# A tiled graph layer on one core: ScalarE copies turned parts ahead of the exponential, and first sums ahead of row places

## What was changed

In ScalarE's loop two pairs of calls are exchanged. The copies of the turned parts of tile t+2 are issued ahead of the exponential of tile t-1. The copy of the first group's sums of tile t-2 is issued ahead of the row places of tile t. All waits, operands and counts stay as they are, and no other engine's order is touched.

```diff
             for t in range(FIRST, LAST + 1):
                 q = t + LEAD
+                copy_parts(t + 2)
                 exponents(t - 1)
-                copy_parts(t + 2)
                 part1(q)
                 copy_features(t + 2)
                 copy_forward(t)
+                copy_sums(t - 2, 0)
                 row_places(t)
-                copy_sums(t - 2, 0)
                 copy_maxima(t)
                 end_places(t + 1)
                 select(t + 3)
```

## What the kernel has to compute

```python
w_m = (efeat @ W_msg + b_msg).reshape(E, in_f, -1)
w_a = (efeat @ W_attn + b_attn).reshape(E, in_f, -1)
h_src = feat[src][:, :, None]
e1 = w_m * h_src
e2 = w_a * h_src
seg_max = jax.ops.segment_max(e2, dst, num_segments=N)
ex = jnp.exp(e2 - seg_max[dst])
denom = jax.ops.segment_sum(ex, dst, num_segments=N)
attn = ex / denom[dst]
ft = jax.ops.segment_sum(e1 * attn, dst, num_segments=N)
return ft.sum(axis=1)
```

## Where the time went without the edit

| | |
|---|---|
| runs before: lowest, median, highest | 1624.0, 1625.65, 1627.71 us |
| the profiled execution: its time, its span | 1624.55, 1622.8 us |
| PE busy | 1305.2 us (80%) |
| DVE busy | 1492.2 us (92%) |
| ACT busy | 1021.2 us (63%) |
| POOL busy | 971.9 us (60%) |
| granted TensorE clock, mean | 0.976 |

### Profiler output for the unedited kernel

How to read it: one execution, slowest core, us unless ns; L and a number is a source line. 1 busy time by engine, 2 the same in 40 slices (tenths; PEclk the granted TensorE clock), 3 DMA queues, 4 the chain that set the end, 5 groups by cost and what they waited for, 6 DMA issues and landing times. The chain is left out here.

```text
span 1622.8 us, 20981 instructions
## 1 busy us (share of the span) xinstructions
PE 1305.2 (80%) x5657; PEld 673.7 (42%) x5657; DVE 1492.2 (92%) x1519; ACT 1021.2 (63%) x2091; POOL 971.9 (60%) x878
## 2 busy tenths in 40 slices
PE   0004899999999999999999999999999999999930
PEld 0002444444444444444444444444444444444420
DVE  7616999999999999999999999999999999999858
ACT  1003676777677776777677777777677766666445
POOL 5777777777677777776777777777777200000064
PEclk9999899999999999999999999999999999999965
DMA  4314444444444444444444444444444432222152
GB/s 109 89 19 118 106 132 127 122 124 132 122 125 116 124 131 124 122 124 130 123 125 116 130 127 127 118 124 131 124 122 120 119 98 88 82 82 85 53 144 76
DMA packets 175997, 182.89 MB, mean 113 GB/s; under 512 B 48245, under 2 KB 131546, under 8 KB 175881
## 3 DMA queue, kind: packets, MB, share of 16 engines
q1 hardware_dynamic: 142217, 159.14, 31.2%
q0 software_dynamic: 33664, 22.42, 9.7%
HBM read 92.56 MB, written 88.73 MB: 112 GB/s over the span
## 5 line engine op out<-in xcount | busy, mean ns | idle before, releaser
L538 POOL DMA_INDIRECT split<-x_parts,edge_src x784 | 873.9, 1115 | 325.8 <-issue 221.2
L868 PE MATMUL bank_sum<-em,row_onehot 128*128 128x512 f32 x1744 | 853.7, 602 | 28.8 <-ACT sum_rows L710 28.8
L1106 DVE TENSOR_TENSOR em<-bank_prod,h_rows 128x1024 f32<-128x1024 f32 x440 | 515.3, 1212 | 39.6 <-issue 33.1
L868 PEld LDWEIGHTS bank_sum<-em,row_onehot 128*128 128x128 f32 x1744 | 304.1, 189 | 262.4 <-issue 229.7
L1124 DVE TENSOR_TENSOR em<-em 128x1024 f32<-128x1024 f32 x220 | 267.3, 1216 | 3.5 <-ACT em L669 3.5
L856 PE MATMUL bank_prod<-w_rows,partsT 100*128 100x512 bf16 x880 | 267.8, 386 | 1.6 <-DVE em L1106 1.5
L1149 DVE TENSOR_TENSOR em<-em,bank_max 128x2048 f32<-128x2048 f32 x110 | 250.5, 2277 | 2.2 <-ACT node_max L701 2.2
L710 ACT COPY sum_rows<-bank_sum 128x512 f32<-128x512 f32 x218 | 125.7, 576 | 167.1 <-PE bank_sum L868 167.1
L693 ACT COPY chunk_fwd<-bank_max 128x512 f32<-128x512 f32 x110 | 64.5, 586 | 237.2 <-PE bank_max L798 237.2
L669 ACT ACTIVATE em<-em 128x2048 f32<-128x2048 f32 x110 | 210.4, 1913 | 1.8 <-DVE em L1149 1.7
L538 POOL DMA_INDIRECT rec<-sums,rec_from_i x4 | 4.0, 1000 | 277.5 <-DMA sums<-sum_rows 276.6
(11 more groups left out here) (194 smaller groups left out, 1241.5 us busy)
## 6 DMA issues: line engine op xcount, KB each, us to landing
sums<-sum_rows SPq DMA_DIRECT2D x110, 512.0 KB, 3.0
rec<-split_records SPq DMA_DIRECT2D x220, 144.0 KB, 2.2
split_records<-split SPq DMA_DIRECT2D x97, 288.0 KB
mask<-tile_table SPq DMA_DIRECT2D x110, 192.0 KB, 3.3
split<-x_parts,edge_src POOLq DMA_INDIRECT x784
rel<-tile_table SPq DMA_DIRECT2D x110, 64.0 KB, 2.9
edge_feat<-in_features SPq DMA_DIRECT2D x97, 64.0 KB
flag<-tile_table SPq DMA_DIRECT2D x110, 2.0 KB
```

What stands on the lines that cost most here:

```text
L538: return nc.gpsimd.indirect_dma_start(out, None, src, bass.IndirectOffsetOnAxis(idx, 0))
L868: mm = nc.tensor.matmul(sums_bank(t, g)[:, :], row_onehot[:, t % RING, g, :], em[:, t % RING, s * GROUPS + g, :, :, :].rearrange("p i m o ...
L1106: V.tensor_tensor(em[:, v, 2 * j:2 * j + 2, :, :, :].rearrange("p s i m o -> p s i (m o)"), bank_prod[j % 2][:, :, :].rearrange("p s (i x) ...
```

## Timing with the edit

Change in run time: -2.3%.

The changed kernel takes 1588.68 us (median of 4 runs, 1585.28 to 1591.44), the kernel before 1625.18 (4 runs): a ratio of 0.9772, 95% interval 0.975 to 0.9795. The profiled execution took 1589.19, span 1587.4.

What follows compares the result with a forecast made beforehand. VectorE was taken to wait for TensorE, which waits for ScalarE, in a 12.57 us loop. Main stretch 27.8 plus tail 8.1 gives 35.9 off 1624.55: 1588.7, with the median 1.1 above, said as 1589; range 1581 to 1597.

Steps and rivals of the forecast that it cites:

- The loop through ScalarE: Every tile: TensorE's sums, ScalarE's copies and exponential, then the flag matmul close a loop of 12.57 us that holds VectorE.
- VectorE binds next, at 12.25: Main stretch: VectorE becomes last at 12.25 us a tile, saving 0.32 in each of 87 tiles, 27.8 us.
- the first rival: Main loop: VectorE, busy 196.32 of 200 us, binds already, so nothing changes, near 1625.7 us; chance 0.09.
- The waits' size: TensorE's two waits for ScalarE in each tile, 0.66 and 0.25 us, both go: 0.91 off its sequence.
- The tail: Last 18 tiles, without the subtractions: 0.45 us saved a tile, 8.1 us in all, bounds 0 to 16.
- a loop over two tiles closes: Tail: shift, transposes, TensorE's sums and product form a loop of 24.23 us, half of it 12.12 a tile.
- start and end together: Start, drain and closing part: the exchanged calls do nothing where there is no tile, counted as 0.
- the slow rival: Main tiles: flags issued later reach the flag matmul too late; slower through flags or later maxima, about 1637 us, chance 0.10.
- Tails of 4.16 cost about what they cost before: Flag matmul: occasional flag transfers as slow as 4.16 us add no new loss.
- The clock: TensorE's granted clock was 1.00 with 0.91 us idle a tile; new idle time is of that size, no loss counted.

Runs made afterwards that it cites:

- e5: Kernel before plus one unread 128x512 copy on ScalarE per tile, ahead of the exponential: 1679.06 us, ratio 1.0334.
- e8: Changed kernel plus one unread 128x128 subtraction at the end of each VectorE pass: 1636.0 us, ratio 1.008.
- e9: Changed kernel with six places for five in the ring of prepared tiles, SP storing tile q-3 instead of q-2: 1582.3 us, ratio 0.9743.
- e3: Changed kernel with SP issuing the flags behind the store of the sums instead of ahead of the maxima: 1745.75 us, ratio 1.0753.

## Looking back

### Why the prediction was right, and where a term was off

- **The loop through ScalarE (right).** What the two timelines and *e5* to *e8* show is the loop as told: an extra copy of 0.52 on ScalarE moved every tile before and no ordinary tile after, and a VectorE operation of 0.20 did the reverse.
- **VectorE binds next, at 12.25 (right).** The tile of the first stretch was a good price for all the others: the main stretch of *e9* is 87 x 12.25 to within 0.4 us. Its term was 27.8; the changed kernel got 24.9, since the stall took 3.9 back, and *e9* got 28.5.
- **Occupancy was no guide (the first rival, fallen).** VectorE had 98% of the window before and still gave way, because its idle 0.2 us was a wait and not its own.
- **The waits' size (too small).** I took 0.66 + 0.25 = 0.91 off TensorE's sequence. By starts it is more. From the products to the flag matmul it was 820.70 - 819.45 = 1.25 and is 820.74 - 820.21 = 0.53: 0.72. For the second sums, the kernel before had, in the tail,

```profile
1403.48 1.03 PE L808 MATMUL bank_max<-chunk_fwd,end_onehot 128*128 128x256 f32 x4
1404.75 1.10 PE L868 MATMUL bank_sum<-em,row_onehot 128*128 128x512 f32 x2 [0.25 <-ACT sum_rows L710]
1405.69 0.60 PE L856 MATMUL bank_prod<-w_rows,partsT 100*128 100x512 bf16 x2
```

  so it was 1.27 from L808 to the sums, and is now 825.83 - 824.96 = 0.87: 0.40; and from these sums to the next matmul it was 0.94, now 826.69 - 825.83 = 0.86 (L856 follows at 826.69). That is 0.72 + 0.40 + 0.08 = 1.20. A wait's idle time starts at the modelled end of the matmul ahead, which lies behind the point where the next could have started.
- **The tail (mis-sized).** The step "a loop over two tiles closes" gave 12.12 a tile and 8.1 us; the tile is 11.84 and the tail gave 10.63, with one tile of 13.25 in it. Two of its terms were wrong: the 0.91, and the 0.38 from the shift's end to the transposes, which in the kernel before was TensorE arriving, not its response. In the tail after, the shift and the transposes stand so:

```profile
1377.71 2.27 DVE L1149 TENSOR_TENSOR em<-em,bank_max 128x2048 f32<-128x2048 f32 x1
1379.91 2.34 DVE L1106 TENSOR_TENSOR em<-bank_prod,h_rows 128x1024 f32<-128x1024 f32 x2
...
1391.75 2.34 DVE L1106 TENSOR_TENSOR em<-bank_prod,h_rows 128x1024 f32<-128x1024 f32 x2
```

```profile
1380.13 0.63 PE L788 MATMUL bank_max<-ident,chunk_max 128*128 128x128 f32 x4 [0.36 <-DVE em L1149]
```

  The shift ends at 1379.98, the transposes start 0.15 later. With both, the loop is 0.15 + (12.74 - 1.20) + 0.09 + 11.93 = 23.71, half 11.86, and VectorE's own tile is 1391.75 - 1379.91 = 11.84: both limits meet. *e8* adds 0.20 to VectorE behind the shift, which is outside that loop, and its tail tile is 12.04: VectorE sets the tail too.
- **The two misses cancel.** The main stretch gave 3 us less than told, the tail 2.5 more, and start and end together cost 0.1: 35.4 for 35.9. That the sum came out so near was luck; the number was better than its terms.
- **Flags too late (the slow rival, fallen).** The flags' issue did come later as told: from the flag matmul to it is 9.48 in the middle tile, for 9.50. The transfer is 2.6 in *e3*, behind the sums' store, not 2.4, and 1.6 to 2.1 where it bound in the changed kernel's loop, against 2.71 allowed. "Tails of 4.16 cost about what they cost before" named the wrong thing: the late flags after are late issues, behind the gathers.
- **The clock (right but for the stall).** In ordinary tiles the granted clock stayed at its full level, as counted. Behind the idle 2.77 us of the one stall it was down for 3.4 us, and 1.6 of the stall's 3.9 us go with that.
- **The work that I left out.** No step asked what a shorter tile does to an engine that had a reserve. GpSimd's was the 92.9 us of waiting for indices, in the same view. With the clock's part, it cost 4 us here, and 25 in *e8*, where the mean gather is longer still (1.280) and no wait for indices is left.

What stays open: why a gather gets through at some boundaries in the row of SBUF operations (the 1.0 to 2.0 us ones) and at others not, and so why no kernel with a tile of 12.57 or more met the long ones.

### What to carry to other kernels

An engine that is busy 98% may still wait for a loop over another: look at what its last few tenths wait for, and at what a loop closes over, before its instructions are cut. Where two edits each remove more than the gap to the next limit, the first to come gets the gain; and with the limit moved, ask which engine's reserve was the idle time that you just took. Size a wait from start to start of the same two instructions with and without it, not by its idle figure. When a stall costs more than its wait, read the granted clock behind it.

### What the runs showed of the hardware

- A gather issued by GpSimd takes 0.94 us beside VectorE operations with an operand in PSUM (0.96 at most), and up to 4.78 beside a row of four with both inputs in SBUF. Gathers over 2.5 us stand in every main loop of the study with tiles of 12.25 or 12.45, and in none with 12.57 or more; that includes the one with a PSUM operation put into the row (longest 1.98).
- The same VectorE operations in another order cost 0.12 us a tile more (12.57 for 12.45), at the step from L1107 to L1132, which waits for it.
- Issued last in SP's pass, behind the sums' store, the flags' transfer of 2 KB took 2.6 us to its reader (*e3*). With TensorE waiting 1.9 us in each tile, the clock of the window from 600 to 800 us fell to 0.95.
- One idle stretch of 2.77 us on TensorE was followed by 3.4 us at the lower clock level, in which four sums took 3.45 us for 1.88 (the changed kernel's stall).
